# Token mixer, linear attention and routed experts: the minima of two feature maps move to ScalarE, the expert bias is prepared with the first gates, and all instruction orders are new

**Trace summary.** One profiled execution on the slowest core, in us unless ns is written; L12 is line 12 of the kernel. 1 busy time (PEld: TensorE's weight loads), 2 busy tenths in 40 slices (PEclk: granted clock), 3 DMA queues, 4 the chain that ended last, 5 costly groups with the idle time before them and its releaser, 6 DMA issues. The chain is left out here.

```text
span 1739.1 us, 37700 instructions
## 1 busy us (share of the span) xinstructions
PE 1580.8 (91%) x12477; PEld 731.3 (42%) x12477; DVE 1383.0 (80%) x3577; ACT 928.9 (53%) x1928; POOL 798.4 (46%) x574
## 2 busy tenths in 40 slices
PE   7999999999999999999999999999999999978767
PEld 2334443444444444444444444444444444433332
DVE  3546778788889888888888888898888888876775
ACT  4555555555555555555555555555555555543332
POOL 0224636454545454545454545454545464554531
PEclk9999999999999999999999999999999999988888
DMA  3222243333333333333333333343333343333333
GB/s 132 81 79 68 63 117 85 95 107 94 108 94 108 94 108 95 107 94 109 92 110 93 110 92 111 90 112 91 112 92 110 109 94 102 72 76 76 76 75 82
DMA packets 77181, 165.81 MB, mean 95 GB/s; under 512 B 6048, under 2 KB 62272, under 8 KB 76992
## 3 DMA queue, kind: packets, MB, share of 16 engines
q1 hardware_dynamic: 76992, 163.42, 35.4%
HBM read 149.34 MB, written 14.05 MB: 94 GB/s over the span
## 5 line engine op out<-in xcount | busy, mean ns | idle before, releaser
L1395 DVE SCALAR_TENSOR_TENSOR gated<-th,x_tile 128x448 f32<-128x448 f32 x504 | 362.0, 747 | 14.9 <-ACT th L1011 10.3
L1011 ACT ACTIVATE th<-ps,b_half 128x448 f32<-128x448 f32 x504 | 297.2, 639 | 108.1 <-DVE gated L1395 44.7
L1143 ACT ACTIVATE f<-ps,packed 128x448 f32<-128x448 f32 (+1 forms) x342 | 197.2, 624 | 119.3 <-PE ps L791 106.0
L463 PE MATMUL ps<-gated,w_half 128*64 128x448 f32 x896 | 212.0, 557 | 51.4 <-DVE gated L1395 51.2
L1268 POOL TENSOR_TENSOR rstd_u<-var_u,exponent 112x8 f32<-112x8 f32 (+1 forms) x57 | 95.2, 1670 | 333.8 <-DVE var_u L1418 333.4
L1732 DVE SCALAR_TENSOR_TENSOR gh<-ps,eb_neg,gate_sp 128x448 f32<-128x448 f32 (+1 forms) x342 | 220.9, 668 | 17.1 <-PE ps L822 12.5
L442 PE MATMUL ps<-h,packed 64*128 64x448 f32 x896 | 207.7, 565 | 2.6 <-DVE g_logit L1649 1.4
L369 PE MATMUL ps<-x_tile,packed 128*64 128x448 f32 x896 | 191.3, 548 | 12.1 <-DMA x_tile<-x_rows 7.1
L846 PE MATMUL ps<-gh,packed 128*64 128x448 f32 (+1 forms) x684 | 165.2, 562 | 22.3 <-DVE gh L1732 21.4
L791 PE MATMUL ps<-y,packed 64*128 64x448 f32 (+1 forms) x684 | 171.9, 577 | 9.8 <-DVE res L1743 3.3
L1268 POOL TENSOR_TENSOR rms_b<-ms_b,exponent 112x8 f32<-112x8 f32 (+1 forms) x57 | 96.7, 1696 | 182.7 <-DVE ms_b L1570 182.5
(11 more groups left out here) (140 smaller groups left out, 3046.5 us busy)
## 6 DMA issues: line engine op xcount, KB each, us to landing
gate_sp<-gates_d SPq DMA_DIRECT2D x112, 672.0 KB, 8.4
x_tile<-x_rows SPq DMA_DIRECT2D x56, 672.0 KB, 7.2
x_tile<-x_rows SPq DMA_DIRECT2D x56, 560.0 KB, 5.2
out<-out_t SPq DMA_DIRECT2D x56, 224.0 KB, 5.0
gates_d<-gates_c SPq DMA_DIRECT2D x112, 10.5 KB
packed<-pack SPq DMA_DIRECT2D x1, 748.0 KB, 9.4
packed<-pack SPq DMA_DIRECT2D x1, 448.0 KB, 6.0
packed<-pack SPq DMA_DIRECT2D x1, 365.0 KB, 3.1
```

Of the source, the lines that this page charges most:

```text
L463: pe.matmul(bank(W3_B, p0=64 * img, p1=64 * img + 64), w3_half[:, m * C:(m + 1) * C], gated[u % 4][:, :], start=(m == 0), stop=False).then ...
L1011: act.activation(th[(u + s) % 4][:, :], bank(W2L_B if u == UNITS - 1 else W2_B[m][u % 2]), ACT.Tanh, bias=b2_half[:, m:m + 1], scale=0.5). ...
L1143: act.activation(f1[j % 4][:, 0:n], bank(H1_B[j // 2][j % 2], n), ACT.Relu, bias=cst("eb1")[:, j // 2:j // 2 + 1]).then_inc(f1_set, 1)
L1395: dve.scalar_tensor_tensor(by_tile(gated[u % 4][:, :]), by_tile(th[(u + s) % 4][:, :]), 1.0, x_view(s, u), ALU.add, ALU.mult).then_inc(gat ...
```

**Starting point.**

| | before |
|---|---|
| median of 3 runs | 1742.86 us (1741.89 to 1748.61) |
| the profiled execution | 1740.92 us, span 1739.1 us |
| TensorE matmul busy | 1580.8 us (91%) |
| VectorE busy | 1383.0 us (80%) |
| ScalarE busy | 928.9 us (53%) |
| GpSimd busy | 798.4 us (46%) |

**Task.**

```python
# 1. token mixer on the 3x3 unfold t of x (576 values per pixel)
h1 = relu(t @ W1 + b1); s = sigmoid(h1 @ W2 + b2); h = (t * s) @ W3 + b3
h = concat(cls_tok, h)                      # 3137 tokens of 64 channels
# 2. linear attention, 8 heads of 8, and a normed residual
a = layernorm(h); u = rmsnorm(a, w_norm1); q, k, v = split(u @ w_qkv)
q = elu(q) + 1; k = elu(k) + 1
kv = sum_n k v^T; z = 1 / (q . sum_n k + 1e-6); att = (q kv z) @ w_out + b_out
g = a + att; h = h + g + rmsnorm(g, w_norm2)
# 3. top 2 of 6 experts, each of three 64x64 layers
y = layernorm(h); logits = relu(y @ rw1 + rb1) @ rw2 + rb2
gates = softmax(top2(softmax(logits)))
e = relu(relu(y @ ew1 + eb1) @ ew2 + eb2) @ ew3 + eb3
out = h + sum(gates * e)
```

**Modification.**

`elu(z) + 1` becomes `max(z + 1, exp(-relu(-z)))`. ScalarE writes `relu(-z)` from PSUM (`low_q` once and `low_k` twice a block) and then exponentiates it in place with scale -1 (`exp_q`, and `exp_k` once for both images); the two minima of VectorE are gone. The experts' bias product moves from an early block into the first `gates_channels`, where TensorE adds `eb3` itself and ScalarE copies the sum over the constant. The lists of calls of all five queues are new, with other PSUM banks and other ordering waits on TensorE; what each call computes is otherwise the same. The lists for the first and last blocks and the banks are left out here, and the loops begin at another point of the block.

```diff
-            def exp_q(r):
+            def low_q(r):
...
-                act.activation(eq[:, 0:n], bank(Q_B, n), ACT.Exp).then_inc(eq_set, 1)
+                act.activation(eq[:, 0:n], bank(Q_B, n), ACT.Relu, scale=-1.0).then_inc(nq_set, 1)
+            def exp_q(r):
...
+                act.wait_ge(nq_set, r + 1)
+                act.activation(eq[:, 0:n], eq[:, 0:n], ACT.Exp, scale=-1.0).then_inc(eq_set, 1)
+            def low_k(r, img):
...
-                act.activation(ek[0:tw, img, 0:nt, :], src[:, :, 0:C], ACT.Exp).then_inc(ek_set, 1)
+                act.activation(ek[0:tw, img, 0:nt, :], src[:, :, 0:C], ACT.Relu, scale=-1.0).then_inc(nk_set, 1)
+            def exp_k(r):
...
+                act.wait_ge(nk_set, 2 * r + 2)
+                act.activation(ek[0:tw, :, 0:nt, :], ek[0:tw, :, 0:nt, :], ACT.Exp, scale=-1.0).then_inc(ek_set, 1)
             def gates_copy(f):
...
+                if f == 1:
+                    for img in range(2):
+                        rows = slice(64 * img, 64 * img + E)
+                        act.activation(cst("eb3")[rows], ps[rows, GT_B, N:N + C], ACT.Copy)
...
-            def elu_q_min(r):
...
-                dve.tensor_scalar(eq[:, 0:n], eq[:, 0:n], 1.0, None, ALU.min).then_inc(eq1_set, 1)
-            def elu_k_min(r):
...
-                dve.tensor_scalar(ek[0:tw, :, 0:nt, :], ek[0:tw, :, 0:nt, :], 1.0, None, ALU.min).then_inc(ek1_set, 1)
...
```

The loop of TensorE:

```diff
             for step in range(16, 52):
-                expert_h1(step - 11, 1); w3(step - 1, 0); w3(step - 1, 1); expert_h2(step - 11, 0)
-                expert_h2(step - 11, 1); channels_u(step - 2); expert_h1(step - 11, 2); kv_prod(step - 2)
-                w3(step - 1, 2); expert_out(step - 11, 0); q_prod(step - 2); w2(step - 1, 4)
-                expert_h2(step - 11, 2); expert_out(step - 11, 1); w1(step, 0); w1(step, 1); w3(step - 1, 3)
-                w1(step, 2); w1(step, 3); kv_outer(step - 2); expert_out(step - 11, 2); gates_channels(step - 10)
-                expert_bias(step - 11); w3(step - 1, 4); attention(step - 8); expert_h1(step - 10, 0)
-                center_a(step - 1); w1(step, 4); out_tokens(step - 11); channels_y(step - 9); att_channels(step - 8)
-                tokens_a(step - 1); router(step - 9); w2(step, 0); out_proj(step - 8); w2(step, 1); logits(step - 9)
-                w2(step, 2); w2(step, 3)
+                w2(step - 1, 0); channels_y(step - 10); out_tokens(step - 13); att_channels(step - 9)
+                tokens_a(step - 2); router(step - 10); out_proj(step - 9); w2(step - 1, 1); expert_h1(step - 11, 1)
+                logits(step - 10); w2(step - 1, 2); w2(step - 1, 3); w3(step - 1, 0); w3(step - 1, 1)
+                expert_h2(step - 11, 0); expert_h2(step - 11, 1); channels_u(step - 2); expert_h1(step - 11, 2)
+                kv_prod(step - 2); q_prod(step - 2); w2(step - 1, 4); expert_h2(step - 11, 2); w3(step - 1, 2)
+                expert_out(step - 11, 0); w1(step, 0); w1(step, 1); expert_out(step - 11, 1); w3(step - 1, 3)
+                w1(step, 2); w1(step, 3); kv_outer(step - 2); expert_out(step - 11, 2); gates_channels(step - 10)
+                expert_bias(step - 11); w3(step - 1, 4); attention(step - 8); center_a(step - 1); w1(step, 4)
+                expert_h1(step - 10, 0)
```

The loop of ScalarE:

```diff
             for step in range(16, 52):
-                relu1(step - 12, 2); relu1(step - 12, 3); gate_tanh(step - 2, 7); u_copy(step - 3)
-                relu1(step - 12, 4); relu1(step - 12, 5); exp_k(step - 3, 0); copy_v(step - 3, 0)
-                exp_k(step - 3, 1); gate_exp(step - 11); copy_v(step - 3, 1); gate_tanh(step - 2, 8)
-                exp_q(step - 3); gate_top(step - 11); square_c(step - 10); gates_copy(step - 11)
-                unfold_out(step - 2); relu1(step - 11, 0); relu1(step - 11, 1); xc_copy(step - 2); hidden(step - 1)
-                y_copy(step - 10); att_copy(step - 9); square_a(step - 2); xt_copy(step - 2); router_relu(step - 10)
-                gate_tanh(step - 1, 0); gate_tanh(step - 1, 1); gate_tanh(step - 1, 2); gate_tanh(step - 1, 3)
-                gate_tanh(step - 1, 4); gate_tanh(step - 1, 5); gate_tanh(step - 1, 6); square_b(step - 9)
+                square_c(step - 10); gates_copy(step - 11); unfold_out(step - 2); hidden(step - 1)
+                xc_copy(step - 2); relu1(step - 11, 0); gate_tanh(step - 1, 0); y_copy(step - 10)
+                gate_tanh(step - 1, 1); att_copy(step - 9); relu1(step - 11, 1); square_a(step - 2)
+                xt_copy(step - 2); router_relu(step - 10); square_b(step - 9); gate_tanh(step - 1, 2)
+                relu1(step - 11, 2); gate_tanh(step - 1, 3); gate_tanh(step - 1, 4); gate_tanh(step - 1, 5)
+                gate_tanh(step - 1, 6); gate_tanh(step - 1, 7); relu1(step - 11, 3); u_copy(step - 2)
+                relu1(step - 11, 4); relu1(step - 11, 5); low_k(step - 2, 0); low_k(step - 2, 1); exp_k(step - 2)
+                copy_v(step - 2, 0); gate_exp(step - 10); gate_tanh(step - 1, 8); copy_v(step - 2, 1)
+                gate_top(step - 10); low_q(step - 2); exp_q(step - 2)
```

The loop of GpSimd:

```diff
             for step in range(16, 52):
-                rstd_b_(step - 8); biased_hn(step - 7); rstd_u_(step); rstd_h_(step - 2); normed_hn(step - 6)
-                weighted_h2(step - 7); rms_b_(step - 7); block_v(step - 7); block_w(step - 7); centered(step - 7)
+                rstd_b_(step - 12); normed_hn(step - 10); rstd_u_(step - 4); rstd_h_(step - 5); rms_b_(step - 11)
+                weighted_h2(step - 11); block_v(step - 11); biased_hn(step - 10); block_w(step - 11)
+                centered(step - 11)
```

The loop of VectorE:

```diff
             for step in range(16, 52):
-                mean_sq_b(step - 9); gate_hidden(step - 11, 0); gate_hidden(step - 11, 1); gate_pixels(step - 1, 5)
-                scale_b(step - 9); gate_hidden(step - 11, 2); gates_part(step - 10, 5); gate_pixels(step - 1, 6)
-                gates_part(step - 10, 6); gates_part(step - 10, 7); gate_hidden(step - 11, 3)
-                gates_part(step - 10, 8); gates_part(step - 10, 9); elu_k_min(step - 2); rms_normed(step - 9)
-                gates_part(step - 10, 10); gates_part(step - 10, 11); elu_k(step - 2, 0); elu_k(step - 2, 1)
-                gates_part(step - 10, 12); gate_pixels(step - 1, 7); gates_part(step - 10, 13); sum_v(step - 9)
-                mean_v(step - 9); gates_part(step - 10, 14); elu_q_min(step - 2); gate_hidden(step - 11, 4)
-                gates_part(step - 10, 15); gate_hidden(step - 11, 5); gates_part(step - 10, 16); elu_q(step - 2)
-                variance_b(step - 9); gates_part(step - 10, 17); gates_part(step - 10, 18); scale_c(step - 9)
-                gates_part(step - 10, 19); gates_part(step - 10, 20); gate_pixels(step - 1, 8); sum_kv(step - 2)
-                result(step - 11); normed_b(step - 9); denominators(step - 8, 0); denominators(step - 8, 1)
-                inverses(step - 8); attended(step - 8, 0); attended(step - 8, 1); cls_attended(step - 8)
-                deviations_a(step - 1); scale_u(step - 1); out_sum(step - 11); residual(step - 8)
-                gates_part(step - 9, 0); gates_part(step - 9, 1); gates_part(step - 9, 2); gate_pixels(step, 0)
-                gate_pixels(step, 1); gate_pixels(step, 2); gate_pixels(step, 3); normed_u(step - 1)
-                gate_pixels(step, 4); gates_part(step - 9, 3); gates_part(step - 9, 4); scale_h(step - 2)
+                gates_part(step - 10, 0); gates_part(step - 10, 1); gate_pixels(step - 1, 2)
+                gates_part(step - 10, 2); gate_pixels(step - 1, 3); mean_sq_b(step - 9); gates_part(step - 10, 3)
+                normed_u(step - 2); gate_pixels(step - 1, 4); gates_part(step - 10, 4); scale_b(step - 9)
+                gate_hidden(step - 11, 0); gates_part(step - 10, 5); gate_hidden(step - 11, 1)
+                gate_hidden(step - 11, 2); gate_hidden(step - 11, 3); gates_part(step - 10, 6)
+                gate_pixels(step - 1, 5); gates_part(step - 10, 7); gate_pixels(step - 1, 6); rms_normed(step - 9)
+                gates_part(step - 10, 8); gates_part(step - 10, 9); elu_k(step - 2, 0); gates_part(step - 10, 10)
+                gates_part(step - 10, 11); gate_pixels(step - 1, 7); gates_part(step - 10, 12)
+                gates_part(step - 10, 13); gate_hidden(step - 11, 4); sum_v(step - 9); gate_hidden(step - 11, 5)
+                mean_v(step - 9); gates_part(step - 10, 14); elu_k(step - 2, 1); gates_part(step - 10, 15)
+                gates_part(step - 10, 16); gates_part(step - 10, 17); gates_part(step - 10, 18)
+                gate_pixels(step - 1, 8); gates_part(step - 10, 19); gates_part(step - 10, 20); sum_kv(step - 2)
+                variance_b(step - 9); scale_c(step - 9); elu_q(step - 2); result(step - 11)
+                denominators(step - 8, 0); denominators(step - 8, 1); normed_b(step - 9); inverses(step - 8)
+                scale_h(step - 2); attended(step - 8, 0); attended(step - 8, 1); cls_attended(step - 8)
```

(100 more changed lines are left out.)

1274 lines of the change are left out of this document (595 added, 679 removed).

**After the run.** Run time went down by 4.0%.

The changed kernel takes 1673.91 us (median of 4 runs, 1671.51 to 1676.58), against 1742.38 us for the kernel before: a ratio of 0.960, 95% interval 0.957 to 0.963. The time lies in the predicted range of 1666 to 1729 us, 20 us under the predicted 1694.

A forecast was written before the change was run, and what follows sets the result against it. TensorE was taken to bound the kernel. Shrinking its two waits was to gain near 1.1 us over 44 blocks, about 48 us, and the last 240 us 0 to 5 us: from 1742.38 to 1694 us, range 1666 to 1729.

The forecast's parts named there:

- TensorE's idle time: Steady stretch: TensorE, busy 651.3 of 700 us, bounds the kernel; its idle time, 7%, is what can be won.
- The new order: Loop: gated tiles 0 and 1 ahead of the residual, 2 and 3 between first gate steps; gain about 48 us.
- the freed VectorE time: Two minima taken off VectorE, 0.44 and 0.39 us a block; by itself this was said to move little.
- both waits: TensorE's waits in w3 for a gated tile and in the gates' transpose, 2.0 us a block, shrinking to 0.6 to 1.0.
- The last 240 us: End of the kernel, reordered too, but called short of work rather than of order: gain of 0 to 5 us.
- the 1.4 us: TensorE's longest wait in w3 for a gated tile, once a block, laid to VectorE making four tiles in a row.

**Why the prediction was right, and where it was not.**

**TensorE's idle time is what can be won: right.** It was busy 651.3 of 700 us in the steady stretch before and 687.2 after. TensorE was the floor and not yet what set the pace: its own work is 27 us a block, and the kernel before took 29.07 us for one, by a cycle of VectorE and TensorE that the prediction did not name (below).

**The new order is what moves the end, and the freed VectorE time moves little: right in rank, wrong in size.** The prediction said of the arithmetic that by itself it moves little. With the new arithmetic alone, every order kept, the kernel took 1721.5 us where the kernel before took 1741.1 (ratio 0.988): 0.63 us a block, almost a third of the gain in the loop. With the new orders and the old arithmetic it took 1708.4 us (0.981). Both together take 1673.9 us (0.960), which is 16 us less than the two gains added up would give; some 12 of these lie in the first 17 blocks, and why is open.

**The main cause of the gain is the new orders (with the PSUM banks and ordering waits that came with them, which no run separates): they shorten a block's period from 29.07 to 27.51 us by themselves, and the minima's move takes it on to 27.03.** TensorE's own work, without its waits, fills 27 us of a block, so the loop has reached that limit: all of its waits are 0.2 us a block where they were 2.0. One piece of the order was taken out by itself. Two of a block's nine gated tiles, made ahead of the router's logits in the changed kernel, were put back behind them, and the kernel took 1702.4 us, at 27.71 us a block, although none of the four tiles then in a row was slowed by GpSimd.

**"I expect both waits to shrink to 0.6 to 1.0 us a block in sum, a gain near 1.1 us over 44 blocks": this term was mis-sized.** They closed to less than 0.1 us a block (2.1 us in all over 1000 us), all waits of TensorE to 0.2 us, and the gain was 2.04 us a block. Up to the last block's mixer the trace of after is 77.1 us ahead (1445.9 against 1523.0 us), where 48 had been forecast.

**"The last 240 us: 0 to 5 us" gained: wrong in sign.** From the last block's mixer to the end the kernel takes 228.2 us where it took 216.1. Of the 12 us some 8 are TensorE's busy time for the same matmuls at a mean granted clock of 0.85 in place of 0.88, the rest idle time. No run isolated the last stretch: the kernel with the new orders and the old arithmetic has it as long (228.6 us), the one with the new arithmetic in the old orders has 217.9, so it goes with the new orders; by which call is open.

**That the sum came within 20 us is in part luck.** The two misses are of opposite sign, 29 us too little up to the last block's mixer and 12 to 17 us too much behind it.

**Why `w3` waited was read wrongly.** The prediction put the 1.4 us on four tiles standing in a row. They stand in a row for 2.2 us when nothing disturbs them; in the kernel before they took 3.97 us, because two of them ran into 112x512 products of GpSimd and took 1.47 and 1.51 us instead of 0.62. The wait was not what set the time either. With GpSimd's products held until the fourth tile the wait vanished, and the kernel took 1742.2 us, no less than before (ratio 1.001): the collision moved to the next operations of VectorE, and waits of 0.9 us a block each stood elsewhere.

**What set the time of the kernel before was a cycle.** VectorE works without a gap from the logits (`g_logit`) to the gates' last step (`g_all`), and TensorE without a gap from the gates back to the next logits. The trace of before shows it:

```profile
898.97 0.21 DVE L1649 TENSOR_TENSOR g_logit<-ps,packed 112x48 f32<-112x48 f32 x1 [0.43 <-PE ps L701]
918.16 0.21 DVE L1722 TENSOR_TENSOR g_all<-g_m,g_o 112x48 f32<-112x48 f32 x1
927.97 0.21 DVE L1649 TENSOR_TENSOR g_logit<-ps,packed 112x48 f32<-112x48 f32 x1 [0.43 <-PE ps L701]
```

That is 19.4 us of VectorE (898.97 to 918.37) and 9.6 us of TensorE, 29.0 us for this block of a mean of 29.07. What stands in that stretch of VectorE costs time, whoever waits visibly. Without the minima it took 18.77 us, and the period fell by as much (0.63 us); with GpSimd's products held it stayed at 19.40 us, and the period stayed too. The changed kernel has 16.2 us there (911.00 to 927.16), and its cycle is no longer above TensorE's own 27 us:

```profile
911.00 0.20 DVE L1622 TENSOR_TENSOR g_logit<-ps,packed 112x48 f32<-112x48 f32 x1
926.95 0.21 DVE L1695 TENSOR_TENSOR g_all<-g_m,g_o 112x48 f32<-112x48 f32 x1
937.82 0.21 DVE L1622 TENSOR_TENSOR g_logit<-ps,packed 112x48 f32<-112x48 f32 x1
```

About half of the 3.2 us by which the stretch is shorter are collisions. In one block of before GpSimd's products lengthened four of its operations by 3.1 us (two gated tiles of 0.62 us took 1.47 and 1.51, a gate step of 0.16 us took 0.45, one of 0.20 us took 1.27); in one block of after it is 1.4 us (steps of 0.16 and 0.20 us took 1.05 and 0.66, a gated tile 0.69). The rest are operations that now stand elsewhere. How the orders' gain divides between the two was not tested: no run took the collisions out of the stretch, the held products only moved them inside it.

**A local repair does not do the work of the whole order.** With GpSimd's products held and three operations of VectorE moved from before the gates to behind them, the wait for the gates went to nothing, and the kernel took 1751.8 us (ratio 1.004), as the attention tile came too late by about as much (the way from the gates back to the next logits grew from 9.6 to 10.75 us).

**What to carry to other kernels.**

In a software pipeline, find the cycle first: measure the period, and look for the engine that works without a gap from one TensorE product to the next one that needs it, even if that engine shows 84% of busy time over the whole block. The wait with the largest total may be slack: closing it alone gained nothing here, while two 0.6 us operations put back into the gapless stretch cost 28 us. Where an operation of one kind takes 0.62 us mostly and 1.5 us once a block at the same place, look at what GpSimd does in that moment, and check where the collision goes when it is moved: inside the same stretch it costs as much as before.

**What the runs showed of the hardware.**

- VectorE operations with two inputs in SBUF are held by a GpSimd product of 112x512 that is already under way, until it ends: gated tiles of 0.62 us took 1.47 and 1.51 us and were done 0.48 us after it, gate steps of 0.20 us took 1.09 and 1.27 us and were done within 0.1 us. The hold is in the operation's own duration, so VectorE looks busy and not waiting. The Trainium skill, page "SBUF — State Buffer", section "Who interferes with whom", says that a DVE instruction with two SBUF inputs contends with a GpSimd instruction that reads SBUF, and that the order of issue decides who blocks. This case's trace agrees for these products.
- A small scalar operation with one tensor input was held too: 0.61 us in place of 0.17 for 112x8 at 910.47 in the changed kernel, beside GpSimd's product from 910.01 to 911.05.
- Experts' tiles with one input in PSUM and one in SBUF were not held: `gh` of 128x448 took 0.67 us at 922.51 in the changed kernel, with GpSimd's product from 922.41 to 923.74.
- A reduction of 112x512, with one input, was not held by such a product either: 0.67 us at 923.11, started while that same product ran. The same section says that `tensor_reduce` never contends on trn2; the trace agrees.
- Unexpected: GpSimd's powers of 112x8, which also read SBUF, 1.64 us long each by the trace, held nothing. Gated tiles 0 and 1 of before took 0.62 us each beside one (927.94 to 929.58 us). The rule cited above would have it otherwise if the power held SBUF for all of its recorded time; the measurement decides. Spans on GpSimd are rough, so this says only that such a power is no hindrance, whatever its length.
- One exponential of 112x512 from SBUF took 0.63 us on ScalarE, two of 112x256 from PSUM 0.39 us each, so 0.15 us less in one piece; what part of it the other source has, no run shows.
- In the last stretch, where TensorE is busy 76% of the time, its granted clock is 0.85 to 0.88 on the mean, between its levels of 1.2 and 2.4 GHz; in the steady loop, from 150 to 850 us, it is 1.00 in both kernels.
